# The first block of a four-block transformer kernel on one core, processed in groups of 512 tokens

### Which function is being tuned?

```python
x = x + gru(layernorm(x), Wz, bz, Wh, bh)          # the first block
x = x + six_layers(layernorm(x), Wqkv, q_scale, k_scale, Wo, ln_g, ln_b, W1, b1, W2, b2)
x = x + latent_attention(layernorm(x), Wqa, Wqb, Wkva, Wkvb, Wout, bout)
x = x + mixture_of_experts(layernorm(x), W1, b1, W2, b2, Wg, bg)

def layernorm(x, eps=1e-05):
    return (x - mean(x)) / sqrt(var(x) + eps)

def gru(x, Wz, bz, Wh, bh):
    z = sigmoid(x @ Wz + bz)
    a, b = 1.0 - z, z * (x @ Wh + bh)
    return scan over the tokens: h[t] = a[t] * h[t-1] + b[t]
```

### What was edited?

The input is loaded in four groups, after the identity matrix alone; the rest of the constants follows behind the gates' weights, and the first layer's weights are issued ahead of the weights of the last blocks. Both normalisations go by group: moments on VectorE, reciprocal root on GpSimd; the first normalisation's subtraction and product move to GpSimd, the second's stay on VectorE. The scan's operands get two buffers each. ScalarE writes 1-z and zeroes `kBD`, both on VectorE before. The scan's residual reads the turned input from PSUM, and the copy of it to `xT` is gone. GpSimd zeroes the second half of `vBD` in the middle of the block, and makes the shifted copy and the rotary tables once the first group of the output is normalised. The lines that the diff takes away are those of the functions above and are left out of most of it; a semaphore of a later block is renamed, too (not shown).

```diff
@@ -190,8 +190,8 @@
         late = attT[:, :, :].rearrange("p c k -> p (c k)")
         con, crd = late[:, 0:SEQ], late[:, SEQ:2 * SEQ]
 
-        zs, za = (t1[:, i].rearrange("p h d -> p (h d)") for i in range(2))
-        zb, hs = (t2[:, i].rearrange("p h d -> p (h d)") for i in range(2))
+        zs, za = ([t1[:, i].rearrange("p h d -> p (h d)"), qr[:, i, :]] for i in range(2))
+        zb, hs = ([t2[:, i].rearrange("p h d -> p (h d)"), qr[:, 2 + i, :]] for i in range(2))
 
         wst, wmv = sb("wst", [P, TILES, 6]), sb("wmv", [P, TILES, 2])
@@ -826,10 +787,6 @@
             ins.then_inc(tabs.sem, 1)
 
         def layers_pool(pool):
-            pool.wait_ge(w_out.sem, w_out.after(2 * NGR - 1))
-            pool.wait_ge(zeroed_dve.sem, 1)
-            shifted_copy(pool, xs, 0, xs_part, 0).then_inc(xs_in.sem, 1)
-            turn_tables(pool, 0)
             for i, j, live, has, unit in units(pool):
                 if j == UPB - 1 and live(2):
                     ln_rsqrt(pool, i - 2)
@@ -972,9 +929,6 @@
             moves(i + NB - 1, 2, 3)
 
         def layers_sp(sp):
-            load_rot(sp, 0)
-            for h in range(2):
-                load_qkv(sp, 0, h)
             sp.wait_ge(zeroed.sem, 2)
             with sp.Fori(0, DEPTH - 1) as layer:
                 layer_sp(sp, layer, False)
@@ -1013,17 +967,61 @@
         def xcols(t):
             return xT[:, t * P:(t + 1) * P]
 
+        def wide_turn(pe, g):
+            pe.wait_ge(gru_res.sem, gru_res.after(g))
+            if g:
+                pe.wait_ge(w_keep.sem, w_keep.after(g - 1))
+            for t in range(TG):
+                mm = pe.transpose(bank[7][:, t * P:(t + 1) * P], xcols(g * TG + t), ident)
+            mm.then_inc(w_turn.sem, 1)
+
+        def wide_back(pe, w, g):
+            norm = (n_in, n_out)[w]
+            pe.wait_ge(norm.sem, norm.after(g))
+            if w or g:
+                pe.wait_ge(w_out.sem, w_out.after(NGR * w + g - 1))
+            for t in range(TG):
+                mm = pe.transpose(bank[6][:, t * P:(t + 1) * P], wnorm[:, g * TG + t, 0:D], ident)
+            mm.then_inc(w_back.sem, 1)
+
+        def wide_out(act, w, g):
+            act.wait_ge(w_back.sem, w_back.after(NGR * w + g))
+            act.activation((xn1, uT)[w][:, g * GW:(g + 1) * GW], bank[6][:, :], ACT.Copy).then_inc(w_out.sem, 1)
+
+        def wide_moments(dve, w, g):
+            if w:
+                dve.wait_ge(w_keep.sem, w_keep.after(g))
+            else:
+                dve.wait_ge(ld_x[g].sem, 16 * (2 if g == 0 else 1))
+            for t in range(g * TG, (g + 1) * TG):
+                ins = dve.bn_stats(wst[:, t, :], xtok[:, t, :])
+            ins.then_inc(w_mv.sem, 1)
+            dve.wait_ge(w_mv.sem, w_mv.after(NGR * w + g, 1))
+            for t in range(g * TG, (g + 1) * TG):
+                ins = dve.bn_aggr(wmv[:, t, :], wst[:, t, :])
+            ins.then_inc(w_mv.sem, 1)
+
+        def wide_rsqrt(pool, w, g):
+            c = slice(g * TG, (g + 1) * TG)
+            pool.wait_ge(w_mv.sem, w_mv.after(NGR * w + g))
+            pool.tensor_scalar(wve[:, c], wmv[:, c, 1], EPS, 1.0, ALU.add, ALU.mult).then_inc(w_rs.sem, 1)
+            pool.wait_ge(w_rs.sem, w_rs.after(NGR * w + g, 1))
+            pool.tensor_tensor(wy[:, c], wve[:, c], mhalf[:, 0:TG], ALU.pow).then_inc(w_rs.sem, 1)
+
+        def wide_normalise(eng, w, g):
+            eng.wait_ge(w_rs.sem, w_rs.after(NGR * w + g))
+            for t in range(g * TG, (g + 1) * TG):
+                ins = eng.tensor_scalar(wnorm[:, t, 0:D], xtok[:, t, :], wmv[:, t, 0:1], wy[:, t:t + 1], ALU.subtract, ALU.mult)
+            ins.then_inc((n_in, n_out)[w].sem, 1)
+
+
         def gru_pe(pe):
...
+            def source(g):
+                if g >= 2:
+                    pe.wait_ge(gru_res.sem, gru_res.after(g - 2))
                 for t in range(TG):
...
+                    mm = pe.transpose(bank[4 + g % 2][:, t * P:(t + 1) * P], xtok[:, TG * g + t, :], ident)
                 mm.then_inc(x_turned.sem, 1)
...
 
             def gates(g):
                 pe.wait_ge(w_out.sem, w_out.after(g))
@@ -1033,88 +1031,104 @@
                     mm = pe.matmul(bank[2 * (g % 2) + m][:, :], wzh[:, m, :], xn1[:, g * GW:(g + 1) * GW], start=True, stop=True)
                 mm.then_inc(zh_done.sem, 1)
 
...
+            pe.wait_ge(ld_x[0].sem, 32)
+            wide_back(pe, 0, 0)
+            source(0)
+            pe.wait_ge(ld_gru.sem, 16 * 4)
+            wide_back(pe, 0, 1)
+            gates(0)
+            pe.wait_ge(ld_x[1].sem, 16)
+            source(1)
+            wide_back(pe, 0, 2)
+            gates(1)
+            wide_back(pe, 0, 3)
             for g in range(NGR):
...
+                wide_turn(pe, g)
+                if g + 2 < NGR:
+                    gates(g + 2)
+                    pe.wait_ge(ld_x[g + 2].sem, 16)
+                    source(g + 2)
                 if g >= 2:
...
+                    wide_back(pe, 1, g - 2)
+            wide_back(pe, 1, NGR - 2)
+            wide_back(pe, 1, NGR - 1)
 
         def gru_act(act):
...
+            def gates(g):
+                act.wait_ge(zh_done.sem, zh_done.after(g))
+                if g >= 2:
+                    act.wait_ge(gru_scan.sem, gru_scan.after(g - 2))
+                act.activation(zs[g % 2], bank[2 * (g % 2)][:, :], ACT.Sigmoid, bias=bzh[:, 0:1]).then_inc(z_sig.sem, 1)
+                act.wait_ge(z_sig.sem, z_sig.after(g, 1))
+                act.activation(za[g % 2], zs[g % 2], ACT.Copy, bias=1.0, scale=-1.0).then_inc(z_sig.sem, 1)
 
             def keep(g):
                 act.wait_ge(w_turn.sem, w_turn.after(g))
...
+                act.activation(xtok[:, g * TG:(g + 1) * TG, :].rearrange("p t d -> p (t d)"), bank[7][:, :],
                                ACT.Copy).then_inc(w_keep.sem, 1)
 
+            act.wait_ge(ld_gru.sem, 16 * 4)
+            wide_out(act, 0, 0)
+            wide_out(act, 0, 1)
+            gates(0)
+            wide_out(act, 0, 2)
+            gates(1)
+            wide_out(act, 0, 3)
             for g in range(NGR):
...
+                keep(g)
+                if g + 2 < NGR:
+                    gates(g + 2)
                 if g >= 2:
...
+                    wide_out(act, 1, g - 2)
+            wide_out(act, 1, NGR - 2)
+            wide_out(act, 1, NGR - 1)
 
         def gru_dve(dve):
...
             def scan(g):
+                p = g % 2
+                dve.wait_ge(z_sig.sem, z_sig.after(g, 1))
+                dve.scalar_tensor_tensor(out=zb[p], in0=bank[2 * p + 1][:, :], scalar=bzh[:, 1:2], in1=zs[p],
+                                         op0=ALU.add, op1=ALU.mult).then_inc(gru_b.sem, 1)
                 dve.wait_ge(z_sig.sem, z_sig.after(g))
...
                 dve.wait_ge(gru_b.sem, gru_b.after(g))
...
                 for q in range(GW // SEQ):
                     c = slice(q * SEQ, (q + 1) * SEQ)
...
+                    ins = dve.tensor_tensor_scan(hs[p][:, c], za[p][:, c], zb[p][:, c], 0.0, ALU.mult, ALU.add)
                 ins.then_inc(gru_scan.sem, 1)
                 dve.wait_ge(gru_scan.sem, gru_scan.after(g))
...
+                dve.wait_ge(x_turned.sem, x_turned.after(g))
+                dve.tensor_tensor(xT[:, g * GW:(g + 1) * GW], bank[4 + p][:, :], hs[p], ALU.add).then_inc(gru_res.sem, 1)
+
+            for g in range(NGR):
+                wide_moments(dve, 0, g)
+            dve.wait_ge(ld_gru.sem, 16 * 4)
             for g in range(NGR):
                 scan(g)
...
+                if g >= 1:
+                    wide_moments(dve, 1, g - 1)
+                if g >= 2:
+                    wide_normalise(dve, 1, g - 2)
+            wide_normalise(dve, 1, NGR - 2)
+            wide_moments(dve, 1, NGR - 1)
+            wide_normalise(dve, 1, NGR - 1)
+
+        def gru_pool(pool):
+            for g in range(NGR):
+                wide_rsqrt(pool, 0, g)
+                wide_normalise(pool, 0, g)
+            wide_rsqrt(pool, 1, 0)
+            pool.memset(vBD[:, 1], 0.0).then_inc(zeroed.sem, 1)
+            wide_rsqrt(pool, 1, 1)
+            pool.wait_ge(ld_const.sem, 16)
+            pool.wait_ge(zeroed_k.sem, 2)
+            pool.wait_ge(w_out.sem, w_out.after(NGR))
+            shifted_copy(pool, xs, 0, xs_part, 0).then_inc(xs_in.sem, 1)
+            turn_tables(pool, 0)
+            wide_rsqrt(pool, 1, 2)
+            wide_rsqrt(pool, 1, 3)
+            pool.tensor_copy(causal[:, :, :], cst("causal").rearrange("p (t q) -> p t q", t=NT)).then_inc(cast_done.sem, 1)
+            pool.tensor_copy(identb[:, :], ident).then_inc(cast_done.sem, 1)
+            pool.wait_ge(w_out.sem, w_out.after(2 * NGR - 1))
 
 
         QUADS = ((0, 0, GRP, 1), (1, 0, 2, 2), (1, 2, 2, 2))
...
@@ -1714,11 +1728,17 @@
         def _(sp):
             for x in credited["sp"]:
                 x.start(sp)
-            sp.dma_start(const[:, :], A["const"][:, 0:CONST_N]).then_inc(ld_const.sem, 16)
```

(103 more changed lines are left out.)

### What did one profiled run look like?

The page is one execution under the profiler, slowest core; times in us unless marked ns, Lnnn a source line. Parts: engine busy times, 40 slices in busy tenths (PEclk is TensorE's granted clock), DMA queues, the critical chain, the costliest instruction groups (busy, mean ns, idle before and its releaser), DMA issues. The chain is left out here.

```text
span 2153.5 us, 64790 instructions
## 1 busy us (share of the span) xinstructions
PE 1999.7 (93%) x21603; PEld 1399.6 (65%) x21611; DVE 1533.7 (71%) x3525; ACT 1686.5 (78%) x4274; POOL 1450.0 (67%) x1650
## 2 busy tenths in 40 slices
PE   4799999999999999999999999999999996988696
PEld 2366666666666666666666666666666663656486
DVE  6577777777777777777777777777777763788654
ACT  1588888989898989898989888888888883555355
POOL 2777777777777787877777777777777751244343
PEclk7899999999999999999999999999999997999888
DMA  2232223222233222322223232223633232000023
GB/s 82 49 77 51 64 65 84 62 64 48 62 81 77 55 58 53 88 65 65 55 54 80 72 69 51 60 66 81 142 71 90 64 89 83 2 11 12 15 60 106
DMA packets 189668, 138.95 MB, mean 65 GB/s; under 512 B 47694, under 2 KB 181396, under 8 KB 189444
## 3 DMA queue, kind: packets, MB, share of 16 engines
q1 hardware_dynamic: 187300, 133.09, 25.9%
q0 software_dynamic: 2272, 4.72, 0.7%
HBM read 28.36 MB, written 14.96 MB: 20 GB/s over the span
## 5 line engine op out<-in xcount | busy, mean ns | idle before, releaser
L713 ACT ACTIVATE pr<-bank,mx 128x64 f32<-128x64 f32 x1536 | 336.9, 348 | 0.3 <-DVE mx L791 0.2
L770 DVE TENSOR_TENSOR t<-bank,rot_t 128x512 f32<-128x512 f32 x384 | 262.6, 684 | 95.4 <-PE bank L563 90.3
L860 POOL TENSOR_TENSOR qr<-t 128x512 f32<-128x512 f32 x192 | 245.7, 1280 | 121.1 <-DVE t L771 121.0
L848 POOL TENSOR_TENSOR qr<-qr,rn 128x512 f32<-128x512 f32 x192 | 200.8, 1046 | 174.6 <-DVE rn L753 174.6
L771 DVE TENSOR_TENSOR t<-bank,rot_t 128x512 f32<-128x512 f32 x384 | 260.8, 679 | 0.0
L863 POOL TENSOR_TENSOR kr<-t 128x512 f32<-128x512 f32 x192 | 245.5, 1279 | 0.2 <-DVE t L771 0.2
L866 POOL TENSOR_TENSOR sqh<-sq 128x512 f32<-128x512 f32 x192 | 245.0, 1276 | 0.0
L675 ACT ACTIVATE sq<-bank 128x512 f32<-128x512 f32 x192 | 114.4, 596 | 155.8 <-DVE t L771 155.6
L721 ACT ACTIVATE kBD<-bank 64x512 f32<-64x512 f32 x384 | 228.9, 596 | 3.1 <-PE bank L545 0.8
L563 PE MATMUL bank<-wqkv,xs 128*128 128x512 f32 x384 | 207.5, 622 | 11.2 <-ACT sq L675 4.2
L612 PE MATMUL bank<-kBD,qT 128*32 128x128 f32 x6144 | 207.5, 276 | 0.4 <-ACT bank L660 0.3
(11 more groups left out here) (222 smaller groups left out, 4320.0 us busy)
## 6 DMA issues: line engine op xcount, KB each, us to landing
vBD<-vS SPq DMA_DIRECT2D x1152, 64.0 KB, 2.0
vBD<-vS SPq DMA_DIRECT2D x576, 32.0 KB, 1.8
wqkv<-in_L_ffn_Wqkv_dram SPq DMA_DIRECT2D x12, 768.0 KB, 6.5
rows<-const SPq DMA_DIRECT2D x4, 2244.0 KB, 11.0
wo<-in_L_ffn_Wo_dram SPq DMA_DIRECT2D x12, 256.0 KB, 3.0
t<-rows SPq DMA_DIRECT2D x39, 66.0 KB, 1.8
vBD<-in_L_ffn_W_dram SPq DMA_DIRECT2D x1, 2048.0 KB, 8.7
vBD<-in_L_ffn_W_dram SPq DMA_DIRECT2D x8, 256.0 KB, 7.0
```

What stands on the lines that cost most here:

```text
L713: ins = act.activation(pr[:, slot % 2, hd, :], bank[5][:, hd * 64:(hd + 1) * 64], ACT.Exp, bias=mx[:, slot % 2, hd:hd + 1])
L770: dve.tensor_tensor(t1[:, m], src, tab[:, 0, :].unsqueeze(1).broadcast_to([P, HH, DH]), ALU.mult)
L848: pool.tensor_tensor(x, x, rn[:, slot, half * HH:(half + 1) * HH].unsqueeze(2).broadcast_to([P, HH, DH]), ALU.mult).then_inc(norm.sem, 1)
L860: pool.tensor_tensor(qr[:, slot].rearrange("p (h d) -> p h d", d=DH), t1[:, 0], t2[:, 0], ALU.add).then_inc(q_add.sem, 1)
```

### How fast was the old version?

| | |
|---|---|
| median of 3 runs | 2157.51 us (2155.85 to 2158.79) |
| the profiled execution's own time | 2155.32 us |
| its span in the profile | 2153.5 us |
| busy share of the span | TensorE 93%, ScalarE 78%, VectorE 71%, GpSimd 67% |
| granted TensorE clock, mean of the span | 0.975 |

### What did the forecast say?

Ahead of the layers no engine is full and stages wait for each other; from the first scan VectorE is the limit. Savings of 13, 2 and about 0.5 us gave 15.5 us, hence 2142.5 us, between 2138 and 2149.

### Faster or slower?

Run time stayed within half a per cent, down by 0.30%.

The changed kernel takes 2151.21 us (median of 17 runs, 2148.43 to 2154.85) against 2157.86 us before (17 runs). The ratio is 0.9970, with a 95% interval of 0.9962 to 0.9977: faster by about 6.7 us, less than half of the 15.5 us forecast, and outside the range of 2138 to 2149 us.

What follows compares the result with a forecast made beforehand.

Steps and rivals of the forecast that it cites:

- the price of GpSimd's products: First normalisation on GpSimd: four products at an assumed 0.35 us each, a group costing GpSimd 2.7 us with the root.
- slower products would cost a few us only: First normalisation: the prediction's allowance for slower products on GpSimd, a few us only.
- The first gates: Ahead of the first scan: gates behind the second group's normalisation start near 12, the scan near 15 us, 13 us saved.
- The second half: VectorE from first scan to last normalisation: about 22 us instead of 24.3, 2 us saved.
- Starting the tables and the shifted copy earlier: Between the last normalisation and the layers: these no longer stand at the end, about 0.5 us saved.
- What the front saves does reach the end: Behind the layers' first product the pipeline is the same, so the 15.5 us saved ahead should reach the end.
- The forecast's rival: Layers give the earlier start back (lower clock or late weights): 2156 to 2160 us; chances 0.05 within 0.2%, 0.03 slower.

### Why the direction was right and the size wrong

**The main cause.** The kernel is faster because its first block starts on an input that arrives at 4.40 us instead of 10.04: with the old loads put back into the changed kernel it took 2157.84 us, 1.0003 (0.9994 to 1.0012) of the kernel before, and no gain was left that is clear of the noise. To use it VectorE also had to be free then. Before, the zeros of `kBD`, which ScalarE writes now, held it until 7.61 us; the earlier loads without this move were not run:
```profile
3.71 3.90 DVE L1765 MEMSET kBD<- 128x4608 f32 x1 [3.71 <-issue]
```
The earlier loads and the move of these zeros, put alone into the kernel before, with the input in one transfer that landed at 7.35 us, gave 0.9986 (0.9977 to 0.9995). How much of the rest belongs to the loads by group and how much to the stages by group was not measured apart. The rest of the change (the stages by group, the double buffers, ScalarE's share) holds a second gain of about the same size, which GpSimd's products take back: with the old loads and the first normalisation on VectorE the kernel took 2150.67 us, 0.9967 (0.9955 to 0.9979) of the kernel before.

**The step that failed: the price of GpSimd's products.** The forecast moved the first normalisation's subtraction and product to GpSimd, assumed 0.35 us for each 128x128 tile and had no row for it. The nearest rows of the kernel before were copies, one operation and no scalars:
```profile
L466 POOL COPY xs<-uT 128x255 f32<-128x255 f32 x4 | 1.6, 398 | 6.1 <-ACT uT L389 6.1
```
The trace of the changed kernel shows 0.79 us (0.82 in the mean of all 16): a group takes 4.65 us of GpSimd (1.5 for the root with its gaps, 3.15 for the products), not 2.7, so the second group was ready at 15.11 us instead of about 11. (The forecast's own terms, 1.0 and 4 x 0.35 us, make 2.4; it did not name the other 0.3.) With these products on VectorE four took 1.09 us, the first scan began at 14.56 instead of 20.55 us, the layers at 42.85 instead of 48.71, and the kernel took 2147.67 us, inside the range that the forecast had given. With late loads in both, the same move brought 2157.84 down to 2150.67 us. The forecast did say that slower products would cost a few us only: in the changed kernel moving them away brought the layers 5.9 us forward and the median down by 3.5 us. That alone would have stayed inside its range; with the terms below the time left it. The Trainium skill, "GPSIMD Engine Reference", section 4.1, "Engine selection", advises VectorE for elementwise work and puts GpSimd at about twice its time for two inputs; on this product, with one tensor input and two scalars, the ratio is 3.15 to 1.09, 2.9. The Trainium skill calls one input roughly line rate there; for this product, with 0.79 us against 0.27 from start to start on VectorE, that does not hold.

**The first gates were sized at the wrong rate.** The forecast left 3 us between the start of the first group's gates on TensorE and the first scan, as before (25.25 to 28.14). It took 4.5 us (16.08 to 20.55), because four passes took 3.62 us and not 1.88. 4.1 us from the late group (gates from 16.08 us, not near 12) and 1.5 us from the gates are the 5.6 us by which the scan missed 15 us. Why these passes were slow is shown in part only. The wait for the second group is not the whole reason: with the first gates ahead of that wait they took 3.75 us, TensorE having started at 10.70 us. With 24 needless transposes before, but the wait (3.58 us) left, they took 3.62 us; with the products on VectorE and hardly a wait (0.21 us) 2.34.

**The second half saved nothing.** The forecast gave VectorE 22 us from the first scan to the last normalisation; it took 24.2, before 24.3. Writing 1-z did leave it (4 x 0.43 us), and the wait for one large root (3.32 us) became waits of 0.65 and 1.41 us, but there were two more for the groups' gates and the copy back (0.47 and 0.34 us), the moments by group took 5.0 us in place of 4.4, and the four normalisations 5.2 us in place of 4.2. The last of them took 1.81 us beside GpSimd's cast of the mask. Starting the tables and the shifted copy earlier was to save 0.5 us and saved 0.2 (from the last normalisation to the layers 4.0 us, before 4.23): TensorE's own turn, its rotary product and its first projection are now what the layers wait for.

**What the front saves does reach the end, nearly.** The layers begin 8.0 us earlier; the seventh sequence's shifted copy comes at 245.18 instead of 251.75 us, 6.6 us earlier, the third block sets its constants 5.8 us earlier (1783.4 against 1789.2), and the medians differ by 6.7 us. The 1.4 us between went while the pipeline filled, where TensorE's granted clock averages 0.83 and 0.95 in the second and third sequence's stretch, against 0.85 and 1.00 before; that the clock is the reason was not tried. The forecast's rival, in which the layers give the earlier start back, was right in kind: of 8.0 us they gave back 1.4 up to the seventh sequence and 2.2 up to the third block.

Of the forecast (15.5 us, 15.9 before its terms were rounded), then, 5.6 were lost before the first scan, 2.2 in VectorE's second half, 0.3 between it and the layers, and 1.3 behind the layers' start.

What is not settled: with the products on VectorE the layers began 13.8 us earlier than in the kernel before, and the median of five runs fell by 10.6 us only. In the one profile of that kernel the shift was still 13.1 us where the third block sets its constants (1776.1 against 1789.2 us). The last two blocks, which that edit does not touch, then took 372.7 us in it, against 364.3 before and 364.9 in the changed kernel; 32 products of TensorE ahead of the experts took 7.19 us in it instead of 4.48, at a granted clock of 0.50 instead of 0.84. This slow stretch does not belong to that edit alone: the same products took 7.19 us, and the last two blocks 368.4 and 368.3 us, in the profiles with the old loads put back and with the added transposes. What brings it about stays open, and so does a difference of 2 or 3 us between the shift at the layers and the one in the median.

### What carries over to other kernels?

When work moves to another engine, price it by a row of that operation on that engine, scalars and all; where there is none, that term deserves the widest part of the range, above all when a chain of groups repeats it. In a start-up stage look first at what the first transfer is waiting behind. An engine that is idle just ahead of the critical path (here VectorE, 11 us) is a better home for a short operation than a free engine that is three times slower at it.

### What did the runs show of the hardware?

- TensorE's rate depended on what it had done before. In the changed kernel its first four turns, after 10.6 us without work, took 1.08 us (a turn is a transpose of one tile); with added transposes until 8.6 us, four turns at 10.42 us took 0.66 us, and after 3.58 us of waiting the next took 1.09 us and the gates 3.62 us, not 1.88. The granted clock of that stretch reads:
```profile
15.00:17.00 2.00, 1.90 (x6) 1.42 (x7) 0.00 (x0) 0.60 (x1) 1.73 (x3) 0.50 1.05 409
17.00:19.00 2.00, 2.00 (x4) 0.74 (x3) 0.00 (x0) 0.00 (x0) 2.00 (x4) 0.50 1.10 351
```
  These are windows of the run with the added transposes (stretch, its us, busy us and instructions of TensorE, its weight loads, VectorE, ScalarE and GpSimd, granted clock, DMA share, GB/s). 0.50 is the lower of the two levels, 1.2 GHz. In the changed kernel's own trace the column reads 1.00 over the same slow passes, so the passes' length is the better witness there.
- In the changed kernel the first of the last four products on VectorE, from 42.90 us, took 1.04 us where the median is 0.34; GpSimd's cast ran from 42.82 to 43.86 us:
```profile
42.82 1.04 POOL L1129 CAST causal<-const 128x1024 bf16<-128x1024 f32 x1
```
  The Trainium skill, "SBUF — State Buffer", section "Who interferes with whom", says that a tensor_scalar in VectorE's two-port mode and a GpSimd operation lock each other out for a whole instruction. The traces agree with that in length: 1.04 us for both here, 1.05 us for a product that began at 17.87 us beside the same cast (17.80 to 18.83) in the kernel before, and, with the first normalisation on VectorE, 1.07 us for one that began at 25.21 us and ended just after GpSimd's memset (22.69 to 26.20). That the products ran in this mode no row shows, and no run moved the cast away.
